# A shorter head start of one stream over the other in TensorE's fixed order

### Which function is being tuned?

```python
x = x + xattn0(layernorm(x), ctx)      # 16 heads, causal
x = x + mixture0(layernorm(x))         # 8 experts, top 2, relu, hidden 512
x = x + xattn1(layernorm(x), ctx)      # 16 heads, no mask
x = x + mixture1(layernorm(x))         # gelu
x = x + xattn2(layernorm(x), ctx)      # self attention, cross attention, dense ffn
x = x + gated_attention(layernorm(x))  # 8 experts, each a 16-head attention of x
x = x + xattn3(layernorm(x), ctx)      # rotary, causal, window of 64
x = x + mixture3(layernorm(x))         # silu, hidden 256

def gated_attention(x):                # after the router's gates are known
    for e in experts:
        q, k, v = x @ Wq[e].T + bq[e], x @ Wk[e].T + bk[e], x @ Wv[e].T + bv[e]
        o = softmax(q_h @ k_h.T * scale) @ v_h          # per head h
        out += (o @ Wo[e].T + bo[e]) * gate[..., e]
```

### Which lines change?

The constant that delays stream 1 in the model of the order is 60 instead of 100. Every instruction of the kernel stays; the order in which the steps of the two streams take turns is made anew, on all engines.

```diff
-HEAD_START = 100.0
+HEAD_START = 60.0
 LAST_WAIT = 32.0
```

### What did one profiled run look like?

One profiled execution on the slowest core, in us unless ns is written; L12 is line 12 of the kernel. 1 busy time (PEld: TensorE's weight loads), 2 busy tenths in 40 slices (PEclk: granted clock), 3 DMA queues, 4 the chain that ended last, 5 costly groups with the idle time before them and its releaser, 6 DMA issues.

```text
span 3387.3 us, 63998 instructions
## 1 busy us (share of the span) xinstructions
PE 2826.5 (83%) x24306; PEld 2067.5 (61%) x24306; DVE 1971.8 (58%) x6642; ACT 1443.4 (43%) x3218; POOL 635.2 (19%) x853
## 2 busy tenths in 40 slices
PE   5888988866797988988988988988988988987963
PEld 2444766644575955755756755756755755766852
DVE  2566445466544456666666666666666666665442
ACT  1344434343575844434434434434434434435621
POOL 0122112233312011111111111111111111111043
PEclk8889998988898999999999999999999999998986
DMA  7300656500464600000000000000000000003564
GB/s 258 116 23 23 187 147 190 152 24 26 154 213 140 207 11 8 3 9 8 3 9 7 3 9 8 3 9 8 3 9 7 3 9 4 3 4 99 146 198 125
DMA packets 146512, 217.08 MB, mean 64 GB/s; under 512 B 20377, under 2 KB 99233, under 8 KB 146081
## 3 DMA queue, kind: packets, MB, share of 16 engines
q1 hardware_dynamic: 133920, 187.80, 18.3%
q0 software_dynamic: 12288, 25.19, 2.5%
HBM read 159.83 MB, written 53.08 MB: 63 GB/s over the span
## 4 chain that ended last, share of the span: by engine, by line
PE 56%; DVE 19%; ACT 13%; issue 4%; DMA 4%; POOL 2%; SPq 2%; POOLq 0%; DVEq 0%; ACTq 0%
PE bank L594 5%; ACT ex L1130 5%; PE bank L443 5%; PE bank L610 5%; DVE mx L1594 4%; PE bank L381 4%; PE bank L536 4%; PE bank L387 3%; PE bank L544 3%; PE bank L463 3%; PE bank L447 3%; PE bank L453 3%; DMA expert<-in_moe 2%; PE bank L426 2%; PE bank L432 2%
## 5 line engine op out<-in xcount | busy, mean ns | idle before, releaser
L1130 ACT ACTIVATE ex<-bank 128x512 f32<-128x512 f32 x896 | 483.7, 601 | 634.6 <-PE bank L453 443.6
L1594 DVE TENSOR_REDUCE mx<-bank 128x4 bf16<-128x512 f32 x640 | 408.3, 684 | 108.9 <-PE bank L432 60.2
L943 POOL TENSOR_TENSOR rstd<-vare,power 128x2 f32<-128x2 f32 x192 | 135.7, 707 | 1414.5 <-DVE vare L1387 1414.5
L536 PE MATMUL bank<-qm,expert 128*128 128x128 f32 x1872 | 258.9, 282 | 29.2 <-DMA expert<-in_moe 26.3
L1009 POOL TENSOR_TENSOR oT<-oT 128x128 f32<-128x128 f32 x256 | 118.8, 464 | 828.8 <-DVE oT L1710 828.8
L610 PE MATMUL bank<-ev,ex 128*128 128x65 f32 x2048 | 265.3, 272 | 0.4 <-ACT ex L1130 0.4
L952 POOL DMA_INDIRECT sent<-tail_tok,pos x192 | 191.3, 996 | 384.7 <-DVE pos L1522 341.0
L610 PEld LDWEIGHTS bank<-ev,ex 128*128 128x128 f32 x2048 | 256.4, 192 | 8.4 <-DVE mx L1594 2.1
L536 PEld LDWEIGHTS bank<-qm,expert 128*128 128x128 f32 x1872 | 233.5, 196 | 45.8 <-DMA expert<-in_moe 37.2
L426 PE MATMUL bank<-km,qb 32*128 32x512 bf16 x640 | 135.9, 431 | 133.5 <-DVE mx L1594 39.6
L381 PE MATMUL bank<-hT,wproj 128*128 128x256 f32 x736 | 227.7, 404 | 16.6 <-ACT hT L1093 8.3
(11 more groups left out here) (208 smaller groups left out, 5257.9 us busy)
## 6 DMA issues: line engine op xcount, KB each, us to landing
expert<-in_moe SPq DMA_DIRECT2D x78, 578.0 KB, 4.3
expert<-in_moe SPq DMA_DIRECT2D x78, 512.0 KB, 4.4
expert<-in_moe SPq DMA_DIRECT2D x78, 384.0 KB, 3.6
sent<-zeros SPq DMA_DIRECT2D x8, 2560.0 KB, 9.1
ex<-sent SPq DMA_DIRECT2D x234, 64.0 KB, 3.4
answered<-qm SPq DMA_DIRECT2D x234, 64.0 KB, 4.0
ctxT<-ctx_kept SPq DMA_DIRECT2D x32, 128.0 KB, 2.1
wproj<-in_wproj SPq DMA_DIRECT2D x1, 3328.0 KB
```

What stands on the lines that cost most here:

```text
L536: mm = nc.tensor.matmul(ps[:, chunk(c)], expert[s][:, t % SLOTS, chunk(c)], t_turned[s][:, t % 2, :], start=True, stop=True)
L1130: give(nc.scalar.activation(ex[s][:, i], ps[:].rearrange("p (i q) -> p i q", i=4), ACT.Exp, scale=SCALE), *key)
L1594: give(nc.vector.tensor_reduce(mx[s][:, b, HB * i:HB * i + HB], ps[:].rearrange("p (i k) -> p i k", i=HB), AX.X, ALU.max), *k, "s", b, i)
```

### How fast was the old version?

| | |
|---|---|
| median of 3 runs | 3384.86 us (3382.2 to 3393.5) |
| the profiled execution | 3389.14 us, its span 3387.3 us |
| mean granted clock of TensorE | 0.931 of full speed |
| TensorE (PE) matmul busy | 2826.5 us, 83% |
| TensorE weight load (PEld) busy | 2067.5 us, 61% |
| VectorE (DVE) busy | 1971.8 us, 58% |
| ScalarE (ACT) busy | 1443.4 us, 43% |
| GpSimd (POOL) busy | 635.2 us, 19% |
| chain of waits that ended last | PE 56%, DVE 19%, ACT 13%, issue 4%, DMA 4% |

### What was predicted before the run?

The prediction took TensorE to bound the kernel wherever both streams have work of different kinds. From 3385 us it took 34 saved at the ends and added 10 back: about 3360 us, between 3310 and 3405, faster with chance 0.62.

### What happened to the run time?

Run time went up by 3.0%.

The kernel became slower: 3488.13 us against 3385.15 us, ratio 1.0301 (95% interval 1.0287 to 1.0315), 103 us more.

What follows compares the result with a forecast made beforehand.

Steps and rivals of the forecast that it cites:

- saving of 34 us at the two ends: Start and end of the kernel: less time of one stream alone, 11 us saved at the start and 23 at the end.
- 10 taken back: Mixture pairs and plain attention: 10 us added because two mixtures can't both keep pace and more plain attention meets plain attention.
- nothing in the middle: Middle of the kernel: should hardly move, as the gated attentions of the two streams stay apart.
- What bounds the kernel: TensorE bounds it where the streams' work differs (140.69 of 150 us busy); emptiest with one stream alone at the end (81.19 of 172.3).
- priced all moved work at 0.88: Both ends: work moved beside the other stream runs at about 0.88 busy, from the shared third mixture (131.84 of 150 us).
- the change removes no instruction: Whole kernel: no instruction is removed; the change only moves stream 1 nearer to stream 0.
- The start: 11 us forecast: Start, stream 0 alone: 40 us at 0.63 busy hold 25 us of TensorE work, worth 29 shared, so 11 saved.
- About 35 us of overlap: Each pair of mixtures, taken as end to start with some 20 us between them, would overlap by about 35 us.
- A distance of about 100 us: Stage C: the lag between gated attentions shrinks from about 170 to about 100 us, above their 70, so they stay apart.
- The strongest case against the forecast: Stage C: lag below 70 us, gated attentions overlap, 5 us lost in each of eight cycles, about 3415 us; slower overall 0.23.
- The end: 23 us forecast: End: some 50 us less of one stream alone hold about 24 us of TensorE work, taking 27 shared, so 23 saved.

### Why was the prediction wrong?

The prediction was 3360 us, faster, from a saving of 34 us at the two ends, 10 taken back for mixtures beside each other and for more attention beside attention, and nothing in the middle. Measured was 3488 us with head start 60, against 3385 with 100.

**The main cause.** The two streams fill TensorE best where they do different kinds of work, as a mixture of one beside attention of the other, and the smaller distance between them takes such time away. In the kernel before, the mixtures of the first two layers lie wholly beside the other stream's attention. After the change stretches in which two mixtures run beside each other appear, three of 35 to 40 us. Plain attention lies beside plain attention for 625 us instead of 442, at 0.5 to 0.7 of TensorE's full rate (209.59 us busy at clock 0.75 in 317 us for layer 1's), where a mixture beside attention gives 0.89 to 0.98 (115.17 us busy at 0.99 in 128 us; 131.70 at full clock in 135), and it loses 82 us more. Lost is here what a stretch takes above the prices of its matmuls, each priced at its time at full clock.

The second part is that stream 1 now finishes its attention while stream 0's mixture still runs. Until its own mixture begins it only plans, and stream 0's mixture is left alone: 27.45 us busy at clock 0.82 in 38 us, where the same mixture beside attention had 60.49 of 63 at full clock just before. Three such parts of 38, 40 and 48 us lose 15, 17 and 23 us. Before the change this planning lay beside the other stream's first attention steps, in two gaps that lost 43 us.

By the whole account the stages up to the second mixtures lose 59 us more (20 less at the start, 39 more in attention beside attention with its gaps, 41 more in mixtures of the first two layers, 1 less where two mixtures meet), stage C (the long cyclic part of layers 2 and 3) 30, the third mixture 21, and the end 6 less: with the rounding of the rows, the 106 us by which the profiled execution is longer. The runs bear it out. With the order of the earlier stages changed and the distance of stage C put back the kernel was still 2.41% slower; with the earlier stages left and only the later distance shortened 1.54%; with the short head start kept and stream 1 held before its first mixture, so that no two mixtures meet and stage C has its old distance, 1.26%. So about half of the 103 us hang on the distance at the mixtures and behind them, and the other half on the shorter head start itself and on what the hold costs, which no run separates. The trace of that last run says where this half lies: the start loses 20 us less, attention beside attention 28 more, and stream 0's first mixture, alone for its last 61 us, 19 more.

The waits of TensorE in the stretch of layer 1's attention beside itself, before (653 to 888 us) and then after (647 to 964 us; total, times, longest):

```profile
PE bank L364 <- DVE tail_tok L1393: 30.8, 6, 10.6
...
PE bank L426 <- DVE mx L1594: 5.9, 10, 2.8
```

```profile
PE bank L364 <- DVE tail_tok L1393: 49.7, 13, 11.4
PE bank L426 <- DVE mx L1594: 28.1, 17, 3.3
```

TensorE waits there for VectorE. Its order is fixed, so while it waits for one stream it can't take a step of the other; how often such a step was ready in these moments was not measured. The granted clock is lower where it waits much, between its two levels of 1.2 and 2.4 GHz: 0.78 in that stretch before, 0.75 after, 1.00 where two mixtures run. That agrees with the Trainium skill, "TensorE: Matmul & The Clock Gate", Part 1: "the default state is throttled, and activity releases the throttle".

**What bounds the kernel: right for the rows read, wrong in what was made of them.** TensorE is indeed fullest where the streams differ. The prediction then priced all moved work at 0.88 of TensorE's time, read from the third mixture beside stage C (a busy share; with its clock of 0.92 it is 0.81). The work that moved out of "stream 0 alone" did not go there but into attention beside attention, whose rate in that same trace was 177.63 us busy at clock 0.87 in 211 us, 0.73 of the full rate, and 148.23 at 0.78 in 235 us, 0.49, for layer 1. This is the step that failed, and with it the 10 us taken back for more attention beside attention and for mixtures that meet: the stages up to the second mixtures lose 59 us more, and not a few. 48 us less of stream 0 alone went with 98 us more of attention beside attention (211 to 309 us) before the first mixture.

That the change removes no instruction holds for the kernel's own. In the profile 56 of ScalarE's table loads are gone (84 to 28, 72 us of its time), and the kernel is slower all the same, so this saving did not decide the time.

**The start: 11 us forecast, 20 measured, and given back just behind it.** The stretch of one stream alone loses 20 us less (149 to 101 us). The stretch behind it gives all of that back: layer 0's attention beside itself loses 41 us more, and layer 1's another 41, which the two gaps that are gone (43 us) make up by half.

**Mixtures beside each other: overlap right, cost misread.** About 35 us of overlap were forecast and came, with some luck: the mixtures had been taken to lie some 20 us apart, which holds for the third pair (22 us) and not for the first two (43 and 44), and the first two came nearer by about 70 us (171 to 101 from start to start for the first). The 10 us taken back were for DMA engines that can't feed two mixtures, and for more plain attention beside plain attention. Two mixtures at once ran at full rate for these 35 us (35.00 us busy at clock 1.00, DMA share 0.94; the third pair 36.93 of 40). The cost is around them: the times in which only one stream is in its mixture now lose 70 us in 411 in the first two layers, before 29 in 545, and 32 of the 70 fall where that mixture has only the other's planning beside it. With most of each expert's weights not loaded the gap between the two head starts was 89 us instead of 103, so the DMA feed is about 14 of it.

**Stage C: steady cycles right, the transition missed.** A distance of about 100 us was forecast, it became 77, and the gated attentions stayed apart. The cycle did not change: 256 and 253 us before, 254 and 253 after. In the run with only the later distance shortened the whole of stage C lost 7 us more. The strongest case against the forecast, gated attentions that overlap in every cycle, did not come about. What was missed is that stream 0's first two cycles take 275 us each in the changed kernel, and that 131 us more of C lie beside C; 94 of them are time in which the second and third mixtures no longer lie beside it.

**The end: 23 us forecast, 6 measured.** The time behind stream 0's last mixture fell from 163 to 137 us, by 26 instead of 50. The final gathers of both streams stand on GpSimd in the fixed order, and the steps of stream 0 came to lie behind stream 1's last tiles: 52 gathers of 0.95 us and 0.3 us between them run after the last tile, 32 before the change, and that stretch went from 50 to 75 us. With stream 0's steps moved forward it was 55 us and the kernel 3479 us, so this is worth about 9 us, near the noise.

The Trainium skill says in "Perfetto Trace Analysis", Optimization Strategy, that where the most contended engine changes from one regime to another, interleaving the regimes may help. This case shows it from the other side: in the first two layers the time in which only one stream is in its mixture fell from 545 to 411 us by the account, and these stages lose 59 us more.

**What stays open.** How much of stage C's 30 us is the transition in its first two cycles and how much the longer time at the usual loss was not separated; at the loss of before (263 in 1878 us) 131 us more make 18 of the 30. In the run with stage C's old distance put back it lost 18 us more as well, so the distance in it is not what costs. Nor was a head start between 60 and 100 run.

### What carries over to other kernels?

When a fixed order of two streams is shifted, make a table of what lies beside what (stage by stage, with busy share times granted clock) before pricing the shift: a stretch of one stream alone is only worth closing if its work lands beside something of another kind. Look also at what each stream does just before such a stage: a planning part without TensorE work leaves the other stream's mixture alone. The saving must be priced at the rate of the pairing it moves into, not at the kernel's best pairing. In a cyclic stage the distance may be nearly free, while stages that come once, like the mixtures here, want a distance that covers them: 171 us from start to start kept the first two mixtures (128 us) beside attention, and 101 did not. The order of every engine moves, also that of GpSimd at the very end.

### What had not been expected of the hardware

Two mixtures side by side kept TensorE busy for 35.00 of 35 us at full clock with the DMA engines at 0.94, 315 GB/s, and for 34.65 of 35 us at 347 GB/s in the second pair. The last mixture alone (3245 to 3337 us of the kernel before) kept it busy for only 69.53 of 92 us with them at 0.85, and TensorE waited 21.1 us in it for weights. With loads a sixth of the size (128 of 768 columns, from the fifth tile on) it took 79 us with the DMA engines at 0.50, and the waits for weights were still 11.2 us. So about half of this wait stays when there is far less to move: what the DMA engines can carry is not all that holds a single mixture up. What the other half waits for was not separated.
